# Three steps of the tower's preparation move by one state: DVE's B and C split, softplus's last addition, and Pool's delta-u product

### What is the reference?

```python
def _selective_scan(u, delta, A, Bm, Cm, D):
    deltaA = jnp.exp(delta[..., None] * A)
    dBu = delta[..., None] * Bm[:, :, None, :] * u[..., None]
    _, h = jax.lax.associative_scan(comb, (deltaA, dBu), axis=1)
    y = jnp.einsum('bldn,bln->bld', h, Cm)
    return y + u * D

def _mamba_block(x, ...):
    xz = x @ in_proj_w
    xr, res = jnp.split(xz, 2, axis=-1)
    ...
    xr = silu(causal_conv(xr) + conv_b)
    A = -jnp.exp(A_log)
    x_dbl = xr @ x_proj_w
    dt, Bm, Cm = jnp.split(x_dbl, [DT_RANK, DT_RANK + D_STATE], axis=-1)
    delta = softplus(dt @ dt_proj_w + dt_proj_b)
    y = _selective_scan(xr, delta, A, Bm, Cm, D)
    return y * silu(res) @ out_proj_w

for i in range(N_LAYER):            # 2 layers, 4 sequences
    x = x + _mamba_block(_rmsnorm(x, norm_w[i]), ...)
```

### Which lines change?

On DVE the split of B and C into bf16 pieces (`split_bc`) goes from behind unit 6 to behind unit 7, and softplus's last addition, which writes delta (`softplus_total`), from behind unit 12 to behind unit 13. On POOL the product of delta and u (`xdt_product`), which waits for that addition, goes from ahead of state 13's tail product to just behind it, still ahead of the next iteration's first `dbu_product`. The operations, their shapes and their buffers stay the same.

```diff
             for it in range(ITS):
                 for n in range(NS):
+                    if n == 14 and it + 1 < ITS:
+                        xdt_product(it + 1)
                     if n + 2 < NS:
                         dbu_product(it, n + 2)
                     elif it + 1 < ITS:
                         dbu_product(it + 1, n + 2 - NS)
                     if n == 12 and it + 1 < ITS:
                         softplus_rest(it + 1)
-                    if n == 13 and it + 1 < ITS:
-                        xdt_product(it + 1)
                     tail_product(it, n)
...
                 if n in (2, 3, 4):
                     convolve(nx, n - 2)
-                if n == 6:
+                if n == 7:
                     split_bc(nx)
                 if n == 11:
                     softplus_lost(nx)
-                if n == 12:
+                if n == 13:
                     softplus_total(nx)
```

### Where does the old version spend its time?

One profiled execution on the slowest core, in us unless ns is written; L12 is line 12 of the kernel. 1 busy time (PEld: TensorE's weight loads), 2 busy tenths in 40 slices (PEclk: granted clock), 3 DMA queues, 4 the chain that ended last, 5 costly groups with the idle time before them and its releaser, 6 DMA issues.

```text
span 1742.1 us, 16392 instructions
## 1 busy us (share of the span) xinstructions
PE 1364.8 (78%) x4387; PEld 571.0 (33%) x4387; DVE 1385.8 (80%) x1541; ACT 948.4 (54%) x1523; POOL 1224.2 (70%) x709
## 2 busy tenths in 40 slices
PE   3577788878778787877656899989988998899744
PEld 1222333333233333323245422342234324332323
DVE  2388889888888988888968588868877886878667
ACT  3566565756656575665524544555554555554464
POOL 5579788796978879698857286748664875676431
PEclk8688898888899888889976799989999999899877
DMA  4311010111101010110043000000000000000001
GB/s 63 103 50 49 0 74 24 74 42 49 49 7 74 25 73 24 48 49 1 0 155 120 0 1 1 1 0 0 0 0 1 0 0 0 1 0 0 8 1 36
DMA packets 26308, 52.40 MB, mean 30 GB/s; under 512 B 14392, under 2 KB 20288, under 8 KB 21376
## 3 DMA queue, kind: packets, MB, share of 16 engines
q1 hardware_dynamic: 25472, 50.12, 8.4%
q0 software_dynamic: 768, 1.57, 0.5%
HBM read 49.85 MB, written 1.84 MB: 30 GB/s over the span
## 4 chain that ended last, share of the span: by engine, by line
issue 35%; DVE 16%; PE 14%; POOL 12%; POOLq 12%; DVEq 5%; ACT 5%; DMA 1%; ACTq 1%; SPq 0%
POOL dbu L482 5%; POOLq L485 5%; PE ps L1354 4%; DVE decay L929 4%; DVE arena L934 4%; DVEq L930 3%; DVE hs L929 3%; POOLq L402 2%; PE ps L1329 2%; PE ps L1382 2%; PE ps L1360 2%; POOL arena L422 2%; DVE xc L896 1%; PE ps L1368 1%; PE ps L1300 1%
## 5 line engine op out<-in xcount | busy, mean ns | idle before, releaser
L618 ACT ACTIVATE ps<-delta,A_tok 128x512 f32<-128x512 f32 x384 | 257.3, 685 | 133.6 <-DVE decay L929 82.5
L414 POOL TENSOR_TENSOR dbu<-xdt,arena 128x1536 f32<-128x1536 f32 x86 | 303.6, 3531 | 0.1
L482 POOL TENSOR_TENSOR dbu<-xdt,delta 128x512 f32<-128x512 f32 x192 | 243.2, 1281 | 64.2 <-ACT delta L779 61.2
L1354 PE MATMUL ps<-arena,ident 128*128 128x512 f32 x512 | 271.2, 656 | 1.8 <-DVE arena L934 1.8
L1137 DVE TENSOR_TENSOR_SCAN hs<-ps,dbu 128x512 f32<-128x512 f32 x192 | 220.9, 1206 | 16.2 <-issue 16.2
L771 ACT ACTIVATE ps<-delta,A_mix 128x512 f32<-128x512 f32 x192 | 131.8, 686 | 134.0 <-DVE hs L1137 118.3
L779 ACT ACTIVATE delta<-ps,rmax 128x512 f32<-128x512 f32 x192 | 130.0, 677 | 135.3 <-PE ps L1481 131.2
L1348 PE MATMUL ps<-arena 128*128 128x512 bf16 x128 | 54.1, 423 | 186.8 <-DVE arena L934 185.4
L489 POOL TENSOR_TENSOR zs<-zs,decay 128x1024 f32<-128x1024 f32 x64 | 150.7, 2354 | 57.7 <-DVE decay L1142 55.0
L1477 PE MATMUL ps<-xdt,arena 128*128 128x512 f16 (+1 forms) x412 | 166.5, 404 | 29.4 <-DVE h L1126 17.5
L1481 PE MATMUL ps<-xdt,arena 64*128 64x512 f16 (+1 forms) x412 | 163.4, 397 | 0.0
(11 more groups left out here) (239 smaller groups left out, 2453.5 us busy)
## 6 DMA issues: line engine op xcount, KB each, us to landing
arena<-b_scratch SPq DMA_DIRECT2D x32, 1024.0 KB, 4.8
xdt<-in_L_attn_W_in SPq DMA_DIRECT2D x3, 1536.0 KB, 6.9
decay<-in_L_attn_W_in SPq DMA_DIRECT2D x3, 1536.0 KB, 6.4
out<-h SPq DMA_DIRECT2D x4, 384.0 KB, 2.6
arena<-in_L_tok_in_proj_w SPq DMA_DIRECT2D x2, 576.0 KB, 6.6
zs<-in_L_ffn_w_in SPq DMA_DIRECT2D x1, 768.0 KB, 9.2
arena<-in_L_tok_out_proj_w SPq DMA_DIRECT2D x2, 288.0 KB, 4.5
decay<-in_L_attn_W_in SPq DMA_DIRECT2D x1, 576.0 KB, 4.1
```

What stands on the lines that cost most here:

```text
L414: g.tensor_tensor(dbu_slot(i), xdt_t, row.to_broadcast([P, NC, T]), ALU.mult).then_inc(s("dbu_done"), 1)
L482: g.tensor_tensor(dbu[:, n % 2, c, :], xdt_m[:, c, :], b_m[:, c, :], ALU.mult).then_inc(s("m_dbu_done"), 1)
L618: A(bank(decay_bank(n, c)), delta2[:, it % 2, c, :], ACT.Exp, scale=A_tok[:, it // SEQS, c, n:n + 1]).then_inc(s("decay_ready"), 1)
L1354: last = mm(bank(c), ident[:, :], prod[:, n % 2, c, :], start=False, stop=n == NS - 1)
```

### What were the times without the change?

| what | value |
|---|---|
| median of 3 runs | 1730.24 us (1728.43 to 1735.37) |
| the profiled execution | 1743.85 us, span 1742.1 us |
| PE busy | 1364.8 us (78%) |
| DVE busy | 1385.8 us (80%) |
| ACT busy | 948.4 us (54%) |
| POOL busy | 1224.2 us (70%) |
| mean granted clock of PE | 0.885 of full speed |

### What happened to the run time?

The kernel now needs 2.4% more time.

The changed kernel takes 1776.55 us (median of 4 runs, 1768.78 to 1781.4), the kernel before 1732.8 us (median of 4 runs). The ratio is 1.0235 (95% interval 1.0165 to 1.0306; the ratios given here are not quotients of the two medians): slower, though the interval leaves open whether by more than 2%, and outside the range of the prediction.

What follows compares the result with a forecast made beforehand. DVE looked like the limit where the change acts, but Pool, busy 43.48 of 44.40 us, kept its work. Pool's delay less slack gave 0 to 0.3 us per iteration, 7 x 0.3 = 2 us: 1732 us, range 1720 to 1742.

Steps and rivals of the forecast that it cites:

- the split's hole: DVE's 1.63 us wait before the B and C split; closing it lets unit 7 start at most 0.3 us earlier.
- the split's own 2.0 us: Split work done while ACT copies; moved, it falls after unit 7 and delays unit 8 by about 1.7 us.
- later waits of DVE: DVE's later waits for ACT absorb part of unit 8's delay; 0.5 to 0.9 us reaches TensorE and through it Pool.
- the hole before softplus's last addition: DVE's 3.21 us hole closes but becomes a wait before next unit 0 or the gate; at most 0.6 us survives.
- the sum: Per iteration, Pool 0.5 to 0.9 us later less 0.6 us of slack: 0 to 0.3 us later.
- The other side: Earlier scans shorten Pool's stretched products and waits; gate 2 us earlier, 14 us in all, 1716 us; over 0.5% faster: 0.22.

### Why was the prediction wrong?

The changed kernel took 1776.55 us against 1732.8 before. The cause of the loss: moved by one state, the B and C split runs beside a Pool product, and its last subtraction, which reads two operands from SBUF, waits until that product is over. It takes 3.76 us in the place of 0.69, and the split 5.39 us in the place of 2.03, in each of the seven iterations that prepare a next one. With the split's move alone the kernel took 1779.22 us against 1737.31 before; with all moves kept and the split's remainder held in PSUM, so that no instruction of it reads two SBUF operands, it took 1736.31 us, ratio 1.0002 (0.9981 to 1.0023). This last kernel differs from the changed one only in the operands of the split's three instructions, and the same form of the split in its old place gained nothing (1735.53 us, ratio 0.9994). So this is shown and not argued.

The Trainium skill states the rule: in "SBUF — State Buffer", section "Who interferes with whom", a DVE instruction with two SBUF inputs contends with a GpSimd instruction that reads SBUF, one with at most one SBUF input does not (outside certain fast modes), and the one that issues first holds the shared port for its whole instruction. The trace agrees: with one operand in PSUM the same subtraction took 0.70 us beside a Pool product that had started 0.32 us earlier, with both in SBUF 3.76 us.

Step by step:

- That closing the split's hole would give 0.3 us at most, since ACT makes unit 7's decays after its copies: right. The closing gave 0.26 us. Unit 7 started 0.74 us earlier against unit 6's end; the other 0.48 us came from the matmuls that ACT's copies wait for, 4.78 us in the place of 5.25.
- That the split's own 2.0 us would fall behind unit 7 and delay unit 8 by about 1.7 us: this is the step that failed. The 2.0 us were read in a place where Pool had been idle for 4.98 us, and taken along as if they belonged to the instructions. In the new place Pool is busy, the split measured 5.39 us, and unit 8 started 4.80 us later against unit 6's end (13.25 us in the place of 8.45). Free of the wait for Pool, with the remainder in PSUM, the split measured 2.26 us there and unit 8 started 1.04 us later.
- That later waits of DVE would absorb part of the delay, so that 0.5 to 0.9 us reaches Pool: the absorbing is right, and the size came near by luck. In the kernel with the split in PSUM unit 9 ended 0.44 us later than before, counted from unit 6's end (19.07 against 18.63), so 0.6 of unit 8's 1.04 us was absorbed. Yet state 9's tail product started 1.16 us later (20.39 against 19.23), since it waited for PE's sum, and PE's matmuls ran there at a granted clock of 0.72 in the place of 0.90. Unit 8's delay was itself small only because the matmuls that ACT's copies wait for took 4.17 us in the place of 5.25, at a granted clock of 0.65 against 0.51: unit 7 started 1.09 us earlier than the hole accounts for. In the changed kernel 4.19 of the 4.80 us were left at unit 9's end, and 5.91 us reached the tail product (25.14 against 19.23).
- That closing the hole before softplus's last addition would give nothing, because Pool is busy up to the sum that the gate waits for, and that 0.6 us at most survives: right for the kernel's time, but the gate gained more than 0.6 us, and lost it again behind it. With the addition and delta-u moved alone the kernel took 1736.7 us, ratio 1.0009 (0.9989 to 1.0028); the way from the split to the gate was 0.82 us shorter (58.59 against 59.41), and the way from a gate to the next split 0.83 us longer (43.83 against 43.00). The hole of 3.21 us was taken up by 1.94 us more for the addition, again behind a Pool product, a wait of 0.99 us at the gate, and a wait for ACT behind the gate that grew from 1.08 to 2.15 us. In the changed kernel the way from state 9's tail product to the gate was 1.23 us shorter (40.59 against 41.82): 0.42 us because Pool's last tail product ended earlier, 0.81 us between its end and the gate.
- That the sum would be 0 to 0.3 us later per iteration: without the wait for Pool it came out near, 60.93 us from unit 6's end to the gate against 61.05 before, but as 1.16 us later less 1.28 us earlier, two terms that are each larger than forecast and cancel. With the wait it is 65.73 us.
- The other side, that Pool's stretched products become shorter, 14 us faster: it did not come about. The stretch went from one Pool product to another: beside the addition the product delta·u·B took 3.44 us in the place of 4.94, and the tail product 2.78 us in the place of 1.27. The prediction had seen one direction of the wait here, Pool behind DVE. It took this as a cost of Pool that a move could lift, and did not ask what DVE pays when Pool starts first. The row of that addition said so as well: 2.80 us, where the same instruction took 1.76 us in the first preparation, with no Pool product beside it.

Of the measured loss (gate to gate 107.5 us in the place of 102.2, six periods), 3.1 us per iteration are the split's own lengthening against its PSUM form. In the iteration shown, the changed kernel takes 4.80 us more from unit 6's end to the gate than the one with the split in PSUM: 3.13 us are the split itself, 0.61 us the start of unit 7 (2.96 against 2.35 us behind unit 6's end), and 1.00 us the stretch from unit 8's end to state 9's tail product, where PE's matmuls ran at a lower granted clock (0.60 against 0.72). Whether the late split also causes the 0.61 us no run shows.

### What carries over to other kernels?

Before moving a DVE instruction whose two inputs are both in SBUF, look at what Pool runs at the new place: a duration measured beside an idle Pool does not move with the instruction, and it can grow to the length of Pool's product (3.76 us beside one of 3.61 us here). A wait of this kind shows no idle time and no releaser; it shows as a longer instruction, so compare the median duration of each moved line before and after (0.69 to 3.76 us here). Where the move is wanted, keep one of the inputs in PSUM; and a hole on DVE is worth closing only if Pool and PE, which the next gate waits for, can come earlier too.

### What did the runs show of the hardware that I had not expected?

- The wait works in both directions and goes by who starts first. DVE's addition of 1.76 us alone took 4.75 us behind a Pool product, and Pool's tail product, 1.27 to 1.30 us, took 2.78 us behind that addition.
- The cast of the split reads one operand from SBUF and lengthened too, 0.42 to 0.79 us behind the start of Pool's tail product. Read from PSUM it took 0.69 us, in the old place as in the new one.
- After the late split PE had been idle for 6.07 us (unit 8's result came late), and over the next 2.54 us its granted clock was 0.50, the lower of its two levels; two matmuls (L1340) took 2.07 us, and 1.12 us in the kernel before. The stretch of 7.06 us up to state 9's tail product has a mean of 0.60, where the same step had 0.90 before. With the split in PSUM the clock fell there too, but later: behind 2.93 us of idle PE the same two matmuls took 1.17 us, the four of the sum that follows 3.59 us (3.48 in the changed kernel, 1.98 before), and the mean over its stretch of 6.06 us was 0.72. That kernel was as fast as before, so the clock is not the origin of the loss; behind the late split it made about 1 us of it in the iteration shown.

The timeline of PE, the changed kernel and then the one with the split in PSUM:

```profile
457.91 0.61 PE L1348 MATMUL ps<-arena 128*128 128x512 bf16 x1 [6.07 <-DVE arena L934]
458.45 2.07 PE L1340 MATMUL ps<-arena 12*128 12x512 f32 x2
460.45 3.48 PE L1354 MATMUL ps<-arena,ident 128*128 128x512 f32 x4
...
436.28 0.39 PE L1348 MATMUL ps<-arena 128*128 128x512 bf16 x1 [2.93 <-DVE arena L934]
436.60 1.17 PE L1340 MATMUL ps<-arena 12*128 12x512 f32 x2
437.69 3.59 PE L1354 MATMUL ps<-arena,ident 128*128 128x512 f32 x4
```
